# Moving the last row's projection, statistics and routing to later tiles of an attention and mixture-of-experts kernel

### What does this kernel compute?

```python
# x: (4, 1024, 128); 16 heads of 8; 8 experts, F = 352, each token goes to one expert
x = x + attention(layernorm(x), w_q, w_k, w_v) @ w_o.T
h = layernorm(x)                                  # 4096 tokens
scores = h @ router                               # (4096, 8)
gate, expert = sigmoid(max(scores)), argmax(scores)
routed = (silu((gate*h) @ w1[expert]) * ((gate*h) @ w3[expert])) @ w2[expert]
shared = (silu(h @ ws1) * (h @ ws3)) @ ws2
out = x + shared + routed
```

### Which lines change?

The iterations of the tail at which the last row's steps stand are moved. The sum, the statistics and the first guess of the inverse root of a chunk, in one iteration before, stand in three. The row numbers of an expert and those of the tokens, in one iteration before, stand in two. The counts use accumulator bank 5 in place of 4, and the first transpose of a routed tile's input waits for chunk 6's logits in place of the counts, since bank 4 is free from there.

| step | iteration before | after |
|---|---|---|
| projection and sum of chunk 6, 7 | 11, 12 | 12, 15 |
| statistics of chunk 6, 7 | 11, 12 | 13, 16 |
| means and guess of chunk 6, 7 | 11, 12 | 14, 17 |
| transpose of chunk 6, 7 | 15, 18 | 19, 22 |
| router scores of chunk 6, 7 | 16, 19 | 20, 23 |
| choice, gate, counts | 20, 21, 22 | 25, 26, 27 |
| expert rows, token rows | 23, 23 | 29, 31 |
| table of tiles | 25 | 33 |

```diff
-PROJECT = {11: NCH - 2, 12: NCH - 1}
-TURN2 = {15: NCH - 2, 18: NCH - 1}
-ROUTE = {16: NCH - 2, 19: NCH - 1}
-CHOOSE_LAST, GATE_LAST, COUNT_LAST, PLACE_LAST, TABLE_LAST = 20, 21, 22, 23, 25
+PROJECT = {12: NCH - 2, 15: NCH - 1}
+TURN2 = {19: NCH - 2, 22: NCH - 1}
+ROUTE = {20: NCH - 2, 23: NCH - 1}
+CHOOSE_LAST, GATE_LAST, COUNT_LAST, PLACE_LAST, ROWS_LAST, TABLE_LAST = 25, 26, 27, 29, 31, 33
...
                 if u == COUNT_LAST:
-                    keep_counts(1, 4)
+                    keep_counts(1, 5)
...
                 if j == 0:
-                    pe.wait_ge(counts_kept, 2)
+                    pe.wait_ge(logits_kept, NCH - 1)
...
                     pe.wait_ge(logits_kept, NCH)
-                    count_tokens(1, 4)
+                    count_tokens(1, 5)
...
                 if u in PROJECT:
                     sum_rows(PROJECT[u], LAST_BANK[PROJECT[u]])
-                    row_stats(PROJECT[u], 0, CT)
-                    row_means(PROJECT[u])
-                    root_guess(PROJECT[u])
+                if u - 1 in PROJECT:
+                    row_stats(PROJECT[u - 1], 0, CT)
+                if u - 2 in PROJECT:
+                    row_means(PROJECT[u - 2])
+                    root_guess(PROJECT[u - 2])
...
                 if u == PLACE_LAST:
                     expert_rows(1)
+                if u == ROWS_LAST:
                     token_rows(1)
```

### Where does the old version spend its time?

One profiled execution on the slowest core, in us unless ns is written; L12 is line 12 of the kernel. 1 busy time (PEld: TensorE's weight loads), 2 busy tenths in 40 slices (PEclk: granted clock), 3 DMA queues, 4 the chain that ended last, 5 costly groups with the idle time before them and its releaser, 6 DMA issues.

```text
span 880.9 us, 20759 instructions
## 1 busy us (share of the span) xinstructions
PE 839.1 (95%) x8034; PEld 365.6 (42%) x8034; DVE 724.8 (82%) x935; ACT 681.9 (77%) x1339; POOL 184.1 (21%) x360
## 2 busy tenths in 40 slices
PE   6899999999999999999999999999999989999997
PEld 4433222222223322222332222233223389999997
DVE  6997799999999999999999999999993044655545
ACT  3584799999997899999889999988999922444442
POOL 5264000000003100000410000041006604300175
PEclk9996799999999999999999999999999999999999
DMA  5653911302132030313202020300000120122235
GB/s 149 120 157 89 248 42 26 60 5 60 40 81 58 6 60 4 60 35 81 40 6 42 5 42 21 81 8 5 6 5 29 55 63 1 38 74 61 71 102 147
DMA packets 60401, 50.27 MB, mean 57 GB/s; under 512 B 11952, under 2 KB 49936, under 8 KB 60304
## 3 DMA queue, kind: packets, MB, share of 16 engines
q1 hardware_dynamic: 58088, 44.55, 21.3%
q0 software_dynamic: 2048, 4.20, 1.7%
q10 hardware_dynamic: 168, 0.20, 0.1%
HBM read 29.38 MB, written 19.14 MB: 55 GB/s over the span
## 4 chain that ended last, share of the span: by engine, by line
PE 46%; DVE 29%; issue 12%; POOL 6%; ACT 5%; DMA 1%; SPq 1%; POOLq 0%; DVEq 0%
DVE neg_max L1269 24%; PE ps L1023 15%; PE ps L968 13%; PE ps L1148 5%; POOL k_aug L710 3%; PE ps L1158 3%; ACT probs L797 3%; PE ps L954 3%; PE ps L1135 2%; PE ps L901 2%; POOL v_aug L595 1%; ACT o_rows L841 1%; PE ps L1051 1%; PE ps L906 1%; DVE stats L1197 1%
## 5 line engine op out<-in xcount | busy, mean ns | idle before, releaser
L1269 DVE TENSOR_REDUCE neg_max<-ps 128x1 f32<-128x1024 f32 x512 | 587.2, 1214 | 22.2 <-PE ps L954 21.3
L797 ACT ACTIVATE probs<-ps 128x512 f32<-128x512 f32 x1024 | 554.3, 598 | 41.7 <-PE ps L968 28.8
L1023 PE MATMUL ps<-probs,v_aug 128*32 128x256 f32 x4096 | 327.8, 392 | 12.3 <-ACT o_rows L841 5.9
L954 PE MATMUL ps<-k_aug,q_aug 48*128 48x512 bf16 x1024 | 310.2, 386 | 4.5 <-DVE neg_max L1269 3.0
L968 PE MATMUL ps<-q_aug,k_aug 51*128 51x512 bf16 x1024 | 307.8, 384 | 1.4 <-DVE max_parts L1291 1.0
L1023 PEld LDWEIGHTS ps<-probs,v_aug 128*32 128x32 f32 x4096 | 81.1, 108 | 221.9 <-issue 119.1
L968 PEld LDWEIGHTS ps<-q_aug,k_aug 51*128 51x128 bf16 x1024 | 61.0, 93 | 207.1 <-ACT probs L797 175.3
L1449 DVE TENSOR_TENSOR probs<-probs,ps 128x384 f32<-128x384 f32 x78 | 43.1, 554 | 101.6 <-ACT probs L855 37.8
L855 ACT ACTIVATE probs<-ps 128x384 f32<-128x384 f32 x78 | 38.1, 490 | 55.0 <-PE ps L1135 37.4
L1148 PE MATMUL ps<-probs,q_aug 128*128 128x128 f32 x552 | 69.3, 275 | 1.4 <-DVE q_aug L1462 1.3
L954 PEld LDWEIGHTS ps<-k_aug,q_aug 48*128 48x128 bf16 x1024 | 57.6, 94 | 26.5 <-DVE neg_max L1269 20.8
(11 more groups left out here) (125 smaller groups left out, 435.4 us busy)
## 6 DMA issues: line engine op xcount, KB each, us to landing
q_parts<-probs SPq DMA_DIRECT2D x24, 128.0 KB, 2.4
k_parts<-probs SPq DMA_DIRECT2D x24, 128.0 KB, 2.4
probs<-x_sorted SPq DMA_DIRECT2D x46, 64.0 KB
y_sorted<-probs SPq DMA_DIRECT2D x46, 64.0 KB
q_aug<-q_parts SPq DMA_DIRECT2D x30, 96.0 KB
k_aug<-k_parts SPq DMA_DIRECT2D x30, 96.0 KB
w<-L_ffn_w_eDF SPq DMA_DIRECT2D x2, 1408.0 KB, 8.1
x_sorted<-zeros SPq DMA_DIRECT2D x7, 384.0 KB, 2.8
```

The source lines that it names most:

```text
L797: act.activation(probs[:, n % 2, head_at(n, p), :], ps[:, ring_bank("scores", n, p), :], ACT.Exp).then_inc(exp_done, 1)
L954: mm = pe.matmul(ps[:, tr_bank(w) + half, :], q_aug[rows, g % NG, pair, t * P:(t + 1) * P], k_aug[rows, g % NG, pair, half * CH:(half + 1) ...
L1023: mm = pe.matmul(ps[32 * j:32 * j + 32, ACC, queries], v_aug[:, g % 2, t, j, :], probs[:, n % 2, j, queries], start=(t == 0 and part == 0) ...
L1269: dve.tensor_reduce(neg_max[:, w // UNITS % 2, u:u + 1], ps[:, tr_bank(w):tr_bank(w) + 2, :], mybir.AxisListType.XY, ALU.max, negate=True) ...
```

### How fast was the old version?

| | before |
|---|---|
| median of 3 runs | 876.07 us |
| lowest, highest | 875.59, 878.25 us |
| the profiled execution's own time | 882.81 us |
| its span in the profile | 880.9 us |
| PE busy | 839.1 us (95%) |
| DVE busy | 724.8 us (82%) |
| ACT busy | 681.9 us (77%) |
| POOL busy | 184.1 us (21%) |

### Did it help?

Change in run time: -0.5%.

| | before | after |
|---|---|---|
| median | 877.19 us (9 runs) | 873.11 us (9 runs) |
| lowest | 875.59 us | 872.13 us |
| ratio, 95% interval | | 0.995 (0.9926 to 0.9975) |
| the profiled execution's own time | 882.81 us | 873.11 us |
| its span | 880.9 us | 871.2 us |

What follows compares the result with a forecast made beforehand. TensorE was taken to set the tail's pace: 4.8 us of stalls removed less 0.6 given back is 4.2, taken as 4.5 with tenths around the third stall, so 871.6 us, between 869.9 and 873.9.

Steps and rivals of the forecast that it cites:

- the pace and the end: Tail: TensorE's tiles run gapless except at three places; its last tiles and GpSimd's gathers both start from its progress.
- the three stalls: TensorE's waits at the iteration 11 projection, iteration 15 transpose and a VectorE weight copy: 2.0, 1.5, 1.3 us, all removed.
- the room at one: Transpose moved from iteration 15 to 19: said to have three more tiles than it needs after the normalisation.
- 0.3 us beside them: Around the third stall, the weight copy: some tenths that the wait rows don't count, raising 4.2 to 4.5 us.
- the term of what the routed tiles give back: Routed tiles' weight copies behind the moved routing steps: 0.6 us given back, with 1.24 us to spare per copy.
- the one on choice and gate: Choice and gate in successive tiles, ScalarE's table loads between; counts give TensorE other work there: 0.3 us put.
- the forecast's fear for a slower time: Five routed-tile places each stall TensorE 1.3 us: 877.8 us, more if table loads delay inputs; slower by over 0.3%: 0.03.

### Why the time fell by 3.3 us in the tail, and where the forecast of 4.5 us missed

**The main cause.** TensorE no longer waits for GpSimd at the last row's projection and at its transpose. Before, it stood 2.0 us until GpSimd had scaled the attention heads and 1.5 us until it had normalised the tokens; with the steps one and four tiles later both had been done, but for 0.26 us at the projection. With only these steps moved, and the choice, gate, counts and row numbers left in their old tiles, the tail took 167.60 us, against 171.06 before and 167.80 with the whole change, and the kernel's ratio to before was 0.9941 (0.9916 to 0.9967). With only the routing steps moved the tail took 170.95 us and the ratio was 1.0016 (0.999 to 1.0042).

**Right: the pace and the end.** The forecast said that TensorE sets the pace in the tail, and that both chains that end the kernel start from its progress. From the start of TensorE's last group to the end of the span are 7.3 us before and after, so what TensorE won in the tail came out whole.

**Right: the three stalls, though not their whole size nor the room at one.** The forecast took 4.8 us from the wait rows and 0.3 us beside them. Two are gone, 1.95 us at the projection and 1.73 at the transpose. The third, 1.3 us at the weight copy behind nine row-number operations, is gone from its place too, and a later tile no longer comes 0.2 us late. The forecast also said that the transpose, four tiles later, has three more tiles than it needs. It had 1.95 us, one tile of 2.01, because the projection stands one tile later too and the normalised tokens come 14.0 us behind its start in place of 11.5, with the statistics spread over three tiles. Nothing was lost by that.

**Missed: the term of what the routed tiles give back.** The copies of expert weights that VectorE makes for each routed tile now stand behind the choice of expert, the gate, the counts, the row numbers and the table. For the time that TensorE loses by this the forecast put 0.6 us: 0.25 for the expert rows, 0.05 for the token rows, nothing for the table, and 0.3 for choice, gate and counts together. Between the first matmuls of iterations 24 and 35 the kernel lost 1.82 us to delays before (25.14 against 23.32) and 2.56 us after. Piece by piece:

| place | forecast | measured |
|---|---|---|
| counts, ahead of tile 27 | within the 0.3 | 0.69, of which 0.32 had stood ahead of this stretch before |
| gate, at tile 28 | within the 0.3 | 1.21 |
| expert rows, at tile 31 | 0.25 | 0.42 |
| token rows, at tile 33 | 0.05 | 0.02 |
| table, at tile 35 | 0 | 0 |
| restart of TensorE behind a stall | not counted | 0.22 in sum |

The step that failed is the one on choice and gate. It put 0.3 us on them and the counts without a sum from rows, thought of VectorE's steps and ScalarE's table loads, and left out what the gate sets off on GpSimd: the multiplication of 128x1024 tokens by their gates, 1.90 us long, which starts as soon as the gate is there. In the kernel before it ran from 756.38 to 758.28, when VectorE had only the first routed tile's copy to make, which was done at 758.71, ahead of its need at 758.98:

```profile
756.38 1.90 POOL L668 TENSOR_TENSOR attn<-v_tok,gate 128x1024 f32<-128x1024 f32 x1 [13.29 <-DVE gate L1372]
756.45 0.56 DVE L1449 TENSOR_TENSOR probs<-probs,ps 128x384 f32<-128x384 f32 x1
...
758.18 0.53 DVE L1462 COPY q_aug<-w 128x704 f32 x1 [0.82 <-issue]
...
758.98 1.42 PEld L1148 LDWEIGHTS ps<-probs,q_aug 128*128 128x128 f32 x12
```

After the change it runs among routed tiles, where VectorE copies weights once in every 2.12 us. The copy that met it took 1.80 us in place of 0.53, and TensorE stood 1.0 us:

```profile
756.54 1.90 POOL L668 TENSOR_TENSOR attn<-v_tok,gate 128x1024 f32<-128x1024 f32 x1 [15.86 <-DVE gate L1372]
...
757.02 1.80 DVE L1462 COPY q_aug<-w 128x704 f32 x1 [0.56 <-issue]
```

With the gating cut to one of its eight tiles (seven left ungated), the copy in the same place took 0.53 us and the tail 166.14 us. With all of the gating in eight operations, each held the copy for a tenth of a microsecond or so: it took 0.67 us and the tail 166.39 us. So about 1.2 of the changed kernel's 2.56 us are this collision. The Trainium skill, page "SBUF — State Buffer", section "Who interferes with whom", says that VectorE and GpSimd share a pair of ports, that a copy in a two-port mode needs the pair, and that "Whoever issues first gets the shared pair for the whole instruction; the other fully blocks". These traces agree, though they do not show in which mode the copy ran: the copy ended 0.38 us behind GpSimd's 1.90 us operation, and with short operations it waited only for one. The same page says that an instruction of VectorE with one input in SBUF, outside those modes, does not contend; the trace of the kernel before agrees, where the product of the hidden halves, with its second input from PSUM, ran beside the same GpSimd operation in 0.56 us, its usual time.

**The loads of ScalarE's tables**, the forecast's fear for a slower time, cost TensorE little. Two loads of 1.28 us stand around the exponential. In the changed kernel the product of the hidden halves, behind which VectorE finishes the gate, waited 0.17 us for ScalarE:

```profile
755.59 0.56 DVE L1449 TENSOR_TENSOR probs<-probs,ps 128x384 f32<-128x384 f32 x1 [0.17 <-ACT probs L855]
```

With the loads in place, and the gating cut, iteration 28 started 2.19 us behind 27.

**The split of sum, statistics and guess over three tiles** is worth nothing that the traces show: with them in one tile, at iterations 12 and 13, no wait of TensorE appeared there.

**The sum.** Up to iteration 24 the change won 56.56 - 52.51 = 4.05 us: 1.95 at the projection, 1.73 at the transpose, 0.32 because the counts moved behind that point, and 0.05 that I can't place. From 24 to 35 it lost 25.88 - 25.14 = 0.74 us. That makes 3.3 us. In the forecast's terms the change removed 5.8 us (1.95, 1.73, 0.32 and the 1.82 that the stretch had lost before) where 5.1 was put, and gave back 2.56 where 0.6 was put, so two misses in part cancel. The medians differ by 4.1 us, but their interval reaches from 2.2 to 6.5 us; that 4.1 lies nearer to the forecast 4.5 than the tail's 3.3 does is luck. The kernel before had a median of 876.07 us when the forecast was made and 877.19 in this comparison, and the changed kernel's 873.11 us is 1.5 above the forecast 871.6, in the upper half of its range.

**The spread of the routing steps, once the collision is gone.** With the gating in eight operations the whole change is better than the moved projection and transpose alone: the first matmul of iteration 35 comes 76.92 us behind the tail's first, against 77.84, and 0.16 of these 0.92 us stand at the projection. So moving the routing steps is worth some 0.7 us, as far as two traces tell, when what the gate sets off is cut into short pieces, and nothing when it is not. The times don't tell these two kernels apart (0.9942 and 0.9941).

What stays open: why the counts cost 0.37 us more in front of a routed tile than of a shared one. The trace shows 0.26 us of issue between them and the transpose; the three other kernels with this order were late by 0.62 us against 0.69 here, without such a row of that length, and it wasn't tried apart.

### What carries over to other kernels?

When a step is moved, follow what it releases on the other engines, and lay that against the work it now meets; here the gate's two operations of 0.2 us were harmless, and the 1.90 us operation that they released was not. Long GpSimd operations beside VectorE's copies should be cut into short ones where GpSimd has time to spare: eight pieces had the copy wait 0.14 us where one had it wait 1.27 us, and took GpSimd 3.47 us in place of 1.90. A wait that can be seen in full in the rows, with its supplier done a fixed time later, is the surest gain: move the consumer by as many tiles as the supplier is late, and count every step between the two that moves as well.

### What was not expected of the hardware?

- A VectorE copy of 128x704 float32, SBUF to SBUF, 0.53 us alone, took 1.80 us beside one GpSimd operation of 1.90 us (in two kernels, 1.802 and 1.803 us), and 0.61 to 0.67 us beside a row of eight GpSimd operations of one tile each. Two of these eight, which started while a copy ran, took 0.68 us in place of 0.40.
- The clock in the first 100 us differed between executions, with one stretch at 0.50 before and none under 0.66 after; the tail began between 693.55 and 702.53 us in six kernels whose code up to there is the same. That the clock is the whole cause is not shown. The difference is more than the whole change is worth, and a reason to compare stretches of traces and not their spans.
